# Fused key building in the candidate selection, and counts summed by the comparing instruction, in a 16-image tower on one Trainium2 core

## The chip, the cores and the metric

The kernel runs on one core of one Trainium2 chip. The metric is the device time of one execution in microseconds; a run is one such execution. The engines are PE (matrix multiplication), DVE (vector), ACT (activation functions), POOL (which here only issues indirect gathers) and SP (which issues the plain transfers). They work side by side and wait for each other through semaphores.

## What is computed

Sixteen images of 250 x 64 go through a tower of nine layers to 16 x 242 x 64. Two layers matter here. The sixth (`L2_ffn`) is a product-key memory with eight heads: two sets of 64 sub-keys are scored per token and head, the best 16 of each set make candidates, the best 16 candidates are softmaxed, and they gather rows of a table:

```python
scores, idx = jax.lax.top_k(sim, PK_TOPK)
idx1 = idx[1] * NUM_KEYS
index = (idx0[..., :, None] + idx1[..., None, :]).reshape(b, n, HEADS, PK_TOPK * PK_TOPK)
score = (scores[0][..., :, None] + scores[1][..., None, :]).reshape(b, n, HEADS, PK_TOPK * PK_TOPK)
final_scores, pk_idx = jax.lax.top_k(score, FINAL_TOPK)
final_indices = jnp.take_along_axis(index, pk_idx, axis=-1)
final_scores = jax.nn.softmax(final_scores, axis=-1)
```

The last layer (`L3_ffn`) lets only the tokens through an MLP whose weight is among the 120 largest of the 242 of their image:

```python
weights = (jnp.einsum('bsd,do->bso', x, wr) + br)[..., 0]
_, idx = jax.lax.top_k(weights, k)
sel_idx = idx[:, :kk]
```

## The kernel before, in words

Each image's 242 tokens lie as two tiles of 121 partitions. The program is a loop of 19 **turns** (`TURNS`), written out per engine. In turn k the images are staged: image k runs its *front* (layers one to five and the selection of the product-key memory), image k-1 its *dense* heads and gathered rows, image k-2 its heads' attention, and image k-3 its *back* (the last two layers). The back is cut into 18 numbered slots that stand between the steps of the front (`back_vector`, `back_scalar`, `back_tensor`); from turn 16 on there is no front and the slots run alone. All orders are written by hand, one queue per engine.

**The memory layer.** Six of the eight heads gather rows, two are computed densely against the whole table. In a turn DVE runs `pick_vector` (L823) twice, once per token tile. It finds the top 16 of both key sets (`top16`, L796), builds 50 candidates per head with their scores (`cs`, f32) and table rows (`ci`, uint32, by L839), and finds the top 16 candidates by two rounds of MAX8 and MATCH_REPLACE8 (L851, L856), which mark the chosen ones in `cr`. Then it must carry score and row of each chosen candidate in the same order. For that it packs, for 6 heads x 50 candidates = 300 words per token, two 32-bit **keys** (`kbits`): the high one has the candidate's place and the upper 25 bits of its score (L866), the low one the place, the lower 7 bits of the score and the table row (L868, L871, L874). L877 puts the unchosen to zero, MAX8 and MATCH_REPLACE8 (L883, L889, L895) take the 16 largest keys, and L900 to L905 unpack the row (`idxF`) and the score's bits (`sbits`). Two constants, `high_key` and `low_key`, hold place and head.

**Points.** Through the selection `point_vector` (L1217) inserts 40 items of the other images' work at even distances: mostly L1214, the masking of one of 32 dense steps (PE scores it by L1464 and L1465, ACT takes the exponential by L1003, PE ranks it by L1469, DVE masks, and PE multiplies by L1479), and some steps of the heads' attention (L1205, L1209).

**The gathers.** When the second selection is done, PE turns the indices, and DVE copies them (L756; for image 0 L752) into one of two `idxT` buffers. POOL waits for that and issues 182 indirect gathers for the image (L1147), into five slots of 16; the sums over the gathered rows are made by PE (L1174) and kept by ACT (L1187, L1195) while the next two turns run.

**The ranking of the last layer.** Slots 16 and 17 of the back call `cap_vector` (L1362), once per token tile. `b_sm[:, 0]` holds all 242 weights of the image in every partition. The call takes the token's own weight by a product with the constant `own` and a reduction (L1366, L1368, into `cnt`), marks the equal weights that stand earlier (L1370), adds the larger ones (L1373), and sums that into the token's rank (L1376). Each step waits for the one before on the semaphore `s_dve`. L1350 makes the mask from the counts, L1353 and L1358 add the MLP's output (PE L1658). In a turn with a front, slot 16 stands between L469 and L474 of the causal attention, slot 17 behind L403 and before the first MAX8 of the selection (L799), which waits for ACT's copy of the scores (L979).

## Time and profile before

| | us |
|---|---|
| median of 3 runs (lowest, highest) | 3949.89 (3946.77, 3961.48) |
| profiled execution, its own time | 3957.14 |
| its span, first to last instruction | 3955.3 |
| busy in it: PE | 2923.7 |
| DVE | 2637.3 |
| ACT | 1362.6 |
| POOL | 2789.5 |
| granted TensorE clock, mean | 0.73 |

Busy times of engines overlap, so they don't add up to the span. A turn takes some 230 us; the first three (0 to 2) and the last three carry only part of the work. The profile names instructions by engine, line, and tiles written and read; "idle before" is the time in which the engine had nothing to do in front of an instruction, and the name behind the arrow is what ended it. The chain of waits follows the end of the program back, at each step to what released it. On DVE an instruction may start while the one before is still running, so durations of neighbours overlap; what one of them adds is the distance of their starts, or its share of the chain.

### The profile page before, as it was taken

Reading aid. Unit: us, or ns where it says so; the run is one execution under the profiler, and the core shown is the slowest. Engines: PE = TensorE matmul, PEld = TensorE weight load, DVE = VectorE, ACT = ScalarE, POOL = GpSimd, SP = SyncE. Lnnn points to the kernel's source line nnn. Section 1 sums busy time; section 2 is a strip of 40 time slices with the busy share of each in tenths; the row PEclk is TensorE's granted clock in tenths of the full one; section 3 lists DMA queues with packets and bytes.
Section 4 is the critical chain, followed back from the end, with each engine's and each line's share of the span. In section 5 each row is a group of like instructions: output and inputs, shape, how many; then the busy total and the mean of one; then the engine's idle time right before and its main releaser. Section 6 shows DMA issues by size and latency. Waiting matters only on the chain.

```text
span 3955.3 us, 54188 instructions
## 1 busy us (share of the span) xinstructions
PE 2923.7 (74%) x16742; PEld 1735.7 (44%) x16742; DVE 2637.3 (67%) x12757; ACT 1362.6 (34%) x3554; POOL 2789.5 (71%) x2916
## 2 busy tenths in 40 slices
PE   5267678787778878787787878788777778777744
PEld 3133344453544435454453545445354444444533
DVE  4667657686776768677676867767686876767322
ACT  2122233333424333242433324243343424333422
POOL 0277677777777777777777777777777777777771
PEclk6568668696867869586786958668696877869855
DMA  3022223232322323232232323222232322223320
GB/s 83 14 60 84 63 69 86 55 95 60 86 69 70 86 53 94 60 86 69 70 85 54 95 60 86 68 70 85 53 95 60 86 70 74 75 58 90 86 54 10
DMA packets 123561, 279.33 MB, mean 71 GB/s; under 512 B 53676, under 2 KB 55724, under 8 KB 122886
## 3 DMA queue, kind: packets, MB, share of 16 engines
q0 software_dynamic: 93184, 191.03, 18.4%
q1 hardware_dynamic: 30086, 84.84, 6.7%
q8 instruction: 132, 2.16, 0.2%
q14 instruction: 159, 1.30, 0.1%
HBM read 274.68 MB, written 0.99 MB: 70 GB/s over the span
## 4 chain that ended last, share of the span: by engine, by line
PE 44%; DVE 40%; ACT 10%; issue 4%; POOL 2%; DMA 0%; SPq 0%; POOLq 0%; DVEq 0%; ACTq 0%
PE psum L1174 6%; PE psum L1479 4%; DVE lw L612 4%; DVE kvn L618 4%; DVE qT L1214 3%; PE psum L1108 2%; DVE cr L856 2%; DVE lw L808 2%; DVE kT L1214 2%; DVE i L804 2%; PE psum L461 2%; POOL rowbuf L1147 2%; DVE prT L1248 2%; DVE bv L851 2%; PE psum L1469 2%
## 5 line engine op out<-in xcount | busy, mean ns | idle before, releaser
L1147 POOL DMA_INDIRECT rowbuf<-table,idxT x2912 | 2789.3, 958 | 1081.5 <-issue 883.7
L1469 PE MATMUL psum<-ranks,half_sb 128*128 128x484 f16 x512 | 202.7, 396 | 259.7 <-DVE kT L1214 127.1
L1214 DVE SCALAR_TENSOR_TENSOR qT<-psum,actT 128x484 f32<-128x484 f32 x256 | 167.3, 653 | 212.3 <-ACT actT L1003 212.2
L1479 PE MATMUL psum<-qT,ring 128*128 128x242 f32 x1024 | 280.6, 400 | 0.0
L1479 PE MATMUL psum<-kT,ring 128*128 128x242 f32 x1024 | 264.9, 382 | 0.0
L1066 PE MATMUL psum<-latt,yT 64*121 64x512 f32 x512 | 220.3, 877 | 48.7 <-DVE lw L612 47.6
L1469 PEld LDWEIGHTS psum<-ranks,half_sb 128*128 128x128 f16 x512 | 50.6, 99 | 445.0 <-DVE qT L1214 253.6
L1003 ACT ACTIVATE sm<-psum 128x484 f32<-128x484 f32 x256 | 147.7, 577 | 249.9 <-PE psum L1465 249.9
L1174 PE MATMUL psum<-rowbuf,wmain 128*32 128x128 f32 x4608 | 212.7, 343 | 24.8 <-DMA rowbuf<-table,idxT 24.8
L1479 PEld LDWEIGHTS psum<-qT,ring 128*128 128x128 f32 x1024 | 219.9, 215 | 19.7 <-issue 2.2
L1464 PE MATMUL psum<-score_hi,half_sb 128*128 128x484 f16 x512 | 202.1, 395 | 31.2 <-ACT actT L1003 28.8
L1479 PEld LDWEIGHTS psum<-kT,ring 128*128 128x128 f32 x1024 | 200.1, 197 | 30.8 <-issue 4.6
L1003 ACT ACTIVATE actT<-psum 128x484 f32<-128x484 f32 x256 | 146.9, 574 | 184.1 <-PE psum L1465 183.9
L1465 PE MATMUL psum<-score_lo,half_sb 128*128 128x484 f16 x512 | 200.8, 392 | 0.0
L409 ACT ACTIVATE std<-mv,eps 121x2 f32<-121x2 f32 x112 | 33.0, 294 | 465.3 <-DVE mv L393 464.6
L1174 PEld LDWEIGHTS psum<-rowbuf,wmain 128*32 128x32 f32 x4608 | 154.9, 136 | 57.9 <-DMA rowbuf<-table,idxT 25.4
L1214 DVE SCALAR_TENSOR_TENSOR kT<-psum,sm 128x484 f32<-128x484 f32 x256 | 166.3, 649 | 14.6 <-ACT sm L1003 13.9
L612 DVE TENSOR_TENSOR lw<-psum,sc 121x512 f32<-121x512 f32 x256 | 159.6, 682 | 8.0 <-PE psum L1066 5.4
L422 PE MATMUL psum<-const_sb,y 121*64 121x121 f32 x192 | 59.5, 412 | 142.7 <-DVE y L403 142.5
L1066 PEld LDWEIGHTS psum<-latt,yT 64*121 64x121 f32 x512 | 90.8, 247 | 160.5 <-DVE lw L612 131.4
L618 DVE TENSOR_REDUCE kvn<-lw 121x32 f32<-121x2048 f32 x64 | 146.3, 2286 | 2.2
L1187 ACT ACTIVATE kvT<-psum 128x32 f32<-128x32 f32 (+2 forms) x224 | 43.4, 211 | 263.0 <-PE psum L1174 257.8
(365 smaller groups left out, 6374.7 us busy)
## 6 DMA issues: line engine op xcount, KB each, us to landing
ring<-blocks SPq DMA_DIRECT2D x128, 512.0 KB
rowbuf<-table,idxT POOLq DMA_INDIRECT x2912
xwin<-x SPq DMA_DIRECT2D x32, 272.2 KB
xT_sb<-xT SPq DMA_DIRECT2D x32, 62.5 KB
const_sb<-const SPq DMA_DIRECT2D x1, 1227.0 KB
half_sb<-half SPq DMA_DIRECT2D x1, 1182.0 KB, 21.4
rowbuf<-lattice SPq DMA_DIRECT2D x1, 1024.0 KB, 14.0
out<-h SPq DMA_DIRECT2D x16, 60.5 KB
```

Source lines behind the costliest of these rows:

```text
L461: last = nc.tensor.transpose(bank[0:P, slot(j, t):slot(j, t) + P], pr[:, i, t * T + j * P:t * T + (j + 1) * P], K("ident")[:, 0:P])
L612: nc.vector.tensor_tensor(lw[:, n % 4].rearrange("p (d e) -> p d e", d=8), ps[(0, 1, 2, 4)[n % 4]][0:P, :].rearrange("p (d e) -> p d e", d=8),
L618: nc.vector.tensor_reduce(kvn[:, t, 32 * (c // 4):32 * (c // 4) + 32], lw[:].rearrange("p b (d e) -> p (b d) e", d=8), AX.X, ALU.add).then ...
L1003: nc.scalar.activation(expd[j % 2], ps[4][:, 0:DENSE * T], ACT.Exp, scale=1.0 / SCALE).then_inc(s_d_exp, 1)
L1066: nc.tensor.matmul(ps[(0, 1, 2, 4)[n % 4]][0:P, :], yT2[own, tile(t)], latt[own, 512 * (c // 2):512 * (c // 2) + 512], start=True, stop=Tr ...
L1147: pool.indirect_dma_start(rowbuf[:, n % SLOTS, i], None, table, bass.IndirectOffsetOnAxis(ap=idxT[b % 2][:, at:at + 1], axis=0))\
L1174: last = nc.tensor.matmul(ps[7][32 * g:32 * g + 32, 0:128], weights_of(b, u * GROUP + i), rowbuf[:, (b * UNITS + u) % SLOTS, i], start=a == 0,
L1214: nc.vector.scalar_tensor_tensor(masked[j % 2], ps[5][:, 0:DENSE * T], 64.0, expd[j % 2], ALU.is_gt, ALU.mult)\
L1464: nc.tensor.matmul(ps[4][:, 0:DENSE * T], half_of("sel", 128 * j), score_hi[:], start=True, stop=False)
L1465: nc.tensor.matmul(ps[4][:, 0:DENSE * T], half_of("sel", 128 * j), score_lo[:], start=False, stop=True)\
L1469: nc.tensor.matmul(ps[5][:, 0:DENSE * T], half_of("sel", 128 * j), ranks[:], start=True, stop=True)\
L1479: last = nc.tensor.matmul(ps[6][:, h * T:h * T + T], ring[:, load % RING, n % LOAD, h], masked[j % 2][:, h * T:h * T + T], start=j == 0 an ...
```

## The change

It has two parts. In the selection, the constant `low_key` and the low key's layout are shifted: the score's 7 bits now stand lowest and the table row above them, so that the row is shifted and joined with the constant in one instruction, and the score's bits are masked and joined with that in a second one; a third instruction goes. After the selection the unpacking is changed to that layout. In the ranking, the product with `own` writes its sum (`accum_out`) into `cnt` itself, and so does the comparison that counts the larger weights; the two reductions go, and with each one wait.

```diff
--- before.py
+++ after.py
@@ -865,13 +865,11 @@
             high, low = (K(name).bitcast(u32).rearrange("p (h n) -> p h n", h=GATHERED) for name in ("high_key", "low_key"))
             nc.vector.scalar_tensor_tensor(kbits[:, 0], bits, 7, high, ALU.logical_shift_right, ALU.bitwise_or)\
                 .then_inc(s_dve, seen.one())
-            nc.vector.tensor_scalar(kbits[:, 1], bits, 127, 15, ALU.bitwise_and, ALU.logical_shift_left)\
-                .then_inc(s_dve, seen.one())
             own = ci[:, 0:GATHERED]
-            nc.vector.tensor_tensor(own, own, low, ALU.bitwise_or).then_inc(s_dve, seen.one())
+            nc.vector.scalar_tensor_tensor(own, own, 7, low, ALU.logical_shift_left, ALU.bitwise_or).then_inc(s_dve, seen.one())
             point_vector(dve, seen)
             dve.wait_ge(s_dve, seen.steps)
-            nc.vector.tensor_tensor(kbits[:, 1], kbits[:, 1], own, ALU.bitwise_or).then_inc(s_dve, seen.one())
+            nc.vector.scalar_tensor_tensor(kbits[:, 1], bits, 127, own, ALU.bitwise_and, ALU.bitwise_or).then_inc(s_dve, seen.one())
             dve.wait_ge(s_dve, seen.steps)
             for m in range(2):
                 nc.vector.scalar_tensor_tensor(key[:, m], cr[:, 0:GATHERED], -1.0e38, key[:, m], ALU.is_lt, ALU.mult)\
@@ -897,9 +895,10 @@
                         point_vector(dve, seen)
             dve.wait_ge(s_dve, seen.steps)
             upper, lower = best[:, 0].bitcast(u32), best[:, 1].bitcast(u32)
-            nc.vector.tensor_scalar(idxF[:].rearrange("p (h k) -> p h k", h=GATHERED), lower, ROWS_BITS - 1, None, ALU.bitwise_and)\
+            nc.vector.tensor_scalar(idxF[:].rearrange("p (h k) -> p h k", h=GATHERED), lower, 7, ROWS_BITS - 1,
+                                    ALU.logical_shift_right, ALU.bitwise_and)\
                 .then_inc(s_dve, seen.one())
-            nc.vector.tensor_scalar(sbits[:], lower, 15, 127, ALU.logical_shift_right, ALU.bitwise_and)\
+            nc.vector.tensor_scalar(sbits[:], lower, 127, None, ALU.bitwise_and)\
                 .then_inc(s_dve, seen.one())
             dve.wait_ge(s_dve, seen.steps)
             nc.vector.scalar_tensor_tensor(sbits[:], upper, 7, sbits[:], ALU.logical_shift_left, ALU.bitwise_or)\
@@ -1363,17 +1362,14 @@
 
             own = K("own")[:, t * T:(t + 1) * T]
             tri = K("tri")[:, t * T:(t + 1) * T]
-            nc.vector.tensor_tensor(b_sm[:, 1], b_sm[:, 0], own, ALU.mult).then_inc(s_dve, seen.one())
-            dve.wait_ge(s_dve, seen.steps)
-            nc.vector.tensor_reduce(cnt[:, t:t + 1], b_sm[:, 1], AX.X, ALU.add).then_inc(s_dve, seen.one())
+            nc.vector.scalar_tensor_tensor(b_sm[:, 1], b_sm[:, 0], 1.0, own, ALU.mult, ALU.mult, accum_out=cnt[:, t:t + 1])\
+                .then_inc(s_dve, seen.one())
             dve.wait_ge(s_dve, seen.steps)
             nc.vector.scalar_tensor_tensor(b_sm[:, 1], b_sm[:, 0], cnt[:, t:t + 1], tri, ALU.is_equal, ALU.mult)\
                 .then_inc(s_dve, seen.one())
             dve.wait_ge(s_dve, seen.steps)
-            nc.vector.scalar_tensor_tensor(b_sm[:, 1], b_sm[:, 0], cnt[:, t:t + 1], b_sm[:, 1], ALU.is_gt, ALU.add)\
-                .then_inc(s_dve, seen.one())
-            dve.wait_ge(s_dve, seen.steps)
-            nc.vector.tensor_reduce(cnt[:, 2 + t:3 + t], b_sm[:, 1], AX.X, ALU.add).then_inc(s_dve, seen.one())
+            nc.vector.scalar_tensor_tensor(b_sm[:, 1], b_sm[:, 0], cnt[:, t:t + 1], b_sm[:, 1], ALU.is_gt, ALU.add,
+                                           accum_out=cnt[:, 2 + t:3 + t]).then_inc(s_dve, seen.one())
             dve.wait_ge(s_dve, seen.steps)
 
         def heads_scalar(act, seen, b):
@@ -1857,7 +1853,7 @@
     const = pack(CONST, 128, {
         "ident": np.eye(128), "causal": np.where(j <= i, 0.0, MASKED)[:P, :P], "tri": tiles((j < i) * 1.0),
         "own": tiles((i == j) * 1.0), "high_key": np.broadcast_to(np.tile(place, GATHERED).view(np.float32), (P, GATHERED * n_cand)),
-        "low_key": np.broadcast_to(np.bitwise_or.outer(np.arange(GATHERED, dtype=np.uint32) * NKV, place).reshape(-1).view(np.float32),
+        "low_key": np.broadcast_to(np.bitwise_or.outer(np.arange(GATHERED, dtype=np.uint32) * NKV << 7, place).reshape(-1).view(np.float32),
                                    (P, GATHERED * n_cand)), "cos": cos, "sin": sin,
         "mask1": block(H1, D1) / T, "mask3": np.concatenate([block(H3, D3), np.kron(np.eye(H3), np.ones((D3, 1)))], axis=1),
         "heads": block(H2, PK)[:, ::PK],
```

On DVE the piece of the first selection of image 0 reads so, before (-) and after (+); `lw` is the buffer of the keys, `cs` and `cr` the candidates' scores, `ci` their rows:

```order
-L868 TENSOR_SCALAR lw<-cs 121x300
-L871 TENSOR_TENSOR ci<-ci,const_sb 121x300
-L874 TENSOR_TENSOR lw<-lw,ci 121x300
-L877 SCALAR_TENSOR_TENSOR lw<-cr,lw 121x300 x2
-L883 MAX best<-lw 121x8 x12
+L869 SCALAR_TENSOR_TENSOR ci<-ci,const_sb 121x300
+L872 SCALAR_TENSOR_TENSOR lw<-cs,ci 121x300
+L875 SCALAR_TENSOR_TENSOR lw<-cr,lw 121x300 x2
+L881 MAX best<-lw 121x8 x12
```

Three instructions have become two; the rows behind keep their order under new line numbers. In later turns a dense item (L1214) stands between the two.

Also on DVE, slot 16 in the first turn that has a back; `outT` is the buffer that holds `b_sm`:

```order
-L1345 TENSOR_SCALAR outT<-psum,rows_sb 121x242
-L1366 TENSOR_TENSOR outT<-outT,const_sb 121x242
-L1368 TENSOR_REDUCE cnt<-outT 121x1
-L1370 SCALAR_TENSOR_TENSOR outT<-outT,cnt,const_sb 121x242
-L1373 SCALAR_TENSOR_TENSOR outT<-outT,cnt 121x242
-L1376 TENSOR_REDUCE cnt<-outT 121x1
+L1344 TENSOR_SCALAR outT<-psum,rows_sb 121x242
+L1365 SCALAR_TENSOR_TENSOR outT,cnt<-outT,const_sb 121x242
+L1368 SCALAR_TENSOR_TENSOR outT<-outT,cnt,const_sb 121x242
+L1371 SCALAR_TENSOR_TENSOR outT,cnt<-outT,cnt 121x242
 L474 SCALAR_TENSOR_TENSOR h_3<-psum,rinv,h_3 121x64 x2
```

The reductions are gone, and two of the three remaining instructions write `cnt` as well as `outT`; L474 stands behind them as before.

## Rows read from the trace of the kernel before

**Rows 1.** The page, parts 4 and 5: the chain by engine, and the gathers.

```profile
PE 44%; DVE 40%; ACT 10%; issue 4%; POOL 2%; DMA 0%; SPq 0%; POOLq 0%; DVEq 0%; ACTq 0%
...
L1147 POOL DMA_INDIRECT rowbuf<-table,idxT x2912 | 2789.3, 958 | 1081.5 <-issue 883.7
```

**Rows 2.** Who waited for whom, POOL: us in total, times, longest us.

```profile
POOL rowbuf L1147 <- DVE idxT L756: 25.3, 6, 13.6
```

**Rows 3.** Stretches between index copies: engines busy, granted clock, DMA share, GB/s.

```profile
2488.70:2721.10 232.40, 181.57 (x1038) 107.54 (x1037) 164.26 (x798) 83.55 (x217) 174.93 (x182) 0.74 0.27 74
...
3406.00:3635.50 229.50, 177.93 (x1038) 105.34 (x1037) 163.70 (x798) 83.24 (x217) 174.03 (x183) 0.76 0.26 72
```

**Rows 4.** Instructions in order of time, POOL: start, us, [idle before <-releaser].

```profile
414.16 0.95 POOL L1147 DMA_INDIRECT rowbuf<-table,idxT  x1 [13.58 <-DVE idxT L756]
...
1552.75 1.72 POOL L1147 DMA_INDIRECT rowbuf<-table,idxT  x1 [0.30 <-issue]
...
2721.90 0.96 POOL L1147 DMA_INDIRECT rowbuf<-table,idxT  x1 [2.35 <-DVE idxT L756]
...
3641.75 1.48 POOL L1147 DMA_INDIRECT rowbuf<-table,idxT  x1 [0.30 <-issue]
...
3870.23 0.94 POOL L1147 DMA_INDIRECT rowbuf<-table,idxT  x1 [0.30 <-issue]
```

**Rows 5.** Line L756: ns min/median/max, first and last start in us.

```profile
L756 DVE CAST idxT<-psum x15: 334/348/349, 413.0 to 3635.2; 128x182 uint32<-128x182 f32 x15
```

**Rows 6.** Groups by form, DVE: busy us, mean ns of one, idle before.

```profile
L866 DVE SCALAR_TENSOR_TENSOR lw<-cs,const_sb 121x300 uint32<-121x300 uint32 x32 | 14.9, 466 | 0.0
...
L871 DVE TENSOR_TENSOR ci<-ci,const_sb 121x300 uint32<-121x300 uint32 x32 | 14.7, 460 | 0.0
...
L868 DVE TENSOR_SCALAR lw<-cs 121x300 uint32<-121x300 uint32 x32 | 11.0, 344 | 0.0
...
L905 DVE SCALAR_TENSOR_TENSOR sbits<-best,sbits 121x96 uint32<-121x96 uint32 x32 | 8.3, 259 | 1.1
```

**Rows 7.** The chain in order of time, one selection: start us, us, what.

```profile
1553.04 0.23 DVE lw L868
...
1555.04 0.58 DVE qT L1214
...
1555.67 0.38 PE psum L1469
```

**Rows 8.** Who waited for whom, DVE: us in total, times, longest us.

```profile
DVE qT L1214 <- ACT actT L1003: 212.2, 113, 4.5
...
DVE v L799 <- ACT pks_all L979: 45.3, 16, 4.5
```

**Rows 9.** Instructions in order of time, slot 16 of one turn, then the end.

```profile
1455.57 0.47 DVE L474 SCALAR_TENSOR_TENSOR h<-psum,rinv,h 121x64 f32<-121x64 f32 x2 [1.31 <-PE psum L499]
...
3947.53 0.41 DVE L1366 TENSOR_TENSOR outT<-outT,const_sb 121x242 f32<-121x242 f32 x1
...
3948.42 0.47 DVE L1370 SCALAR_TENSOR_TENSOR outT<-outT,cnt,const_sb 121x242 f32<-121x242 f32 x1
...
3948.93 0.47 DVE L1373 SCALAR_TENSOR_TENSOR outT<-outT,cnt 121x242 f32<-121x242 f32 x1
3949.43 0.41 DVE L1376 TENSOR_REDUCE cnt<-outT 121x1 f32<-121x242 f32 x1
...
3949.51 1.88 PE L1658 MATMUL psum<-w_sb,outT 128*121 128x64 f32 x8 [0.91 <-ACT outT L1441]
3949.87 0.41 DVE L1366 TENSOR_TENSOR outT<-outT,const_sb 121x242 f32<-121x242 f32 x1
...
3952.21 0.16 DVE L1350 SCALAR_TENSOR_TENSOR cnt<-cnt 121x2 f32<-121x2 f32 x1
3952.28 0.28 DVE L1353 TENSOR_TENSOR v<-psum,rows_sb 121x128 f32<-121x128 f32 x1
```

**Rows 10.** Line L1393, ACT: ns min/median/max, first and last start in us.

```profile
L1393 ACT ACTIVATION_READ_ACCUMULATOR pr<-psum,nmax x256: 192/207/224, 554.3 to 3909.1; 121x1 f32 x128
```

## Prediction

> **What bounds the kernel now.** I read the chain of waits first, then the queue of gathers on POOL, then the turns one by one. The chain that ended last lies on PE and DVE for 84% of the span and on POOL for 2% [rows 1], so at first sight POOL is a bystander. The reader should not stop there. POOL issues 2912 indirect gathers, most of them of 0.94 to 0.95 us [rows 4], 0.958 on average [rows 1]; before each stands a pause of 883.7 / 2912 = 0.30 us in which nothing is waited for [rows 1]. So an image's 182 gathers take about 182 x (0.958 + 0.303) = 229.5 us. After the very first index, all its waits for later ones sum to 25.3 us in six [rows 2]. POOL is as good as full.
>
> The other loop, the chain PE-DVE-ACT of one turn, makes the next image's indices. Between the ends of two index copies lie 229.5 us or less in some turns and up to 232.4 in others [rows 3]. The two loops are nearly equal, and each binds in its part of the run. At image 1 POOL waits 13.58 us for the indices; the other five waits (images 6, 7, 8, 10 and 11) share 25.3 - 13.6 = 11.7 us, 2.35 each, the last of them at 2721.90 us [rows 2, 4]. So **the chain sets the time up to image 11**. After that POOL no longer waits: the indices of image 15 are copied from 3635.2 us on in 0.35 us [rows 5], and POOL takes them up only at 3641.75 us, after its usual pause [rows 4], 6.2 us later. So **POOL sets the time from image 11 to the end of its last gather**, 3870.23 + 0.94 = 3871.2 us [rows 4]; the 84 us behind that are the last image's sums, heads and last layer.
>
> **The change, part by part.**
>
> *Key words.* In each of two candidate selections per turn L868 goes, and L871 and L874 become fused instructions. L866, which has the fused form over the same 121x300 words, takes 466 ns on average, the plain L871 460 [rows 6]: exchanging the form costs 6 ns, which I count as nothing. What goes is L868. DVE starts an instruction before the one ahead is over, so its price is not its 344 ns [rows 6] but what it adds to the row: 0.23 us on the chain [rows 7]. Bounds 0.23 and 0.344; I take 0.25, near the row of the chain. The two instructions after the selection (L900, L902) swap one arithmetic step between them: nothing. No DMA is added or moved, no queue is passed, and the dense item that stands between L871 and L874 keeps its place. The instructions are on the chain: it runs through L868 and on to the item L1214, and PE's L1469 is released by that [rows 7].
>
> So a turn's chain gets 2 x 0.25 = 0.5 us shorter. Up to image 11 that binds: 12 turns, 24 selections, 6.0 us. Does POOL let it through? Image 10 starts 22 x 0.25 = 5.5 us earlier, its 182 gathers take as long as now, and the wait before image 11 shrinks from 2.35 - 0.30 = 2.05 us beyond the pause to 1.55. It stays, so POOL starts image 11 6.0 us earlier. Behind it the chain leads, and the other eight selections are worth nothing.
>
> *Counts.* Each call of the last layer's ranking falls from five instructions to three. At the end of the run a call starts at 3947.53 us and the next at 3949.87 us, 2.34 us; its two fused instructions are each followed by the next after 0.51 and 0.50 us [rows 9]. Three fused ones are 0.51 + 0.51 + 0.50 = 1.52 us, plus twice a price **a** for writing the sum out, which no DVE row shows. Its bounds: nothing, and a whole reduction over the 242 elements again, 0.41 us (L1376); DVE's L1350 over two columns with 0.16 us [rows 9] and ACT's read of its accumulator, 0.207 us [rows 10], lie between. I take 0.16, DVE's own row: 0.50 us saved per call (from 0 to 0.82).
>
> In the thirteen turns that carry the last layer beside a front, this is hidden. The first call stands before L474, which then still waits 1.31 us for PE [rows 9]. The second stands before L799, which waits for ACT's copy of the scores: 45.3 us in 16 waits [rows 8], thus 2.8 us on average. Shorter work in front of a wait for another engine only makes the wait longer; what is late next is the same PE and ACT work as now. Even a cost of up to 1.3 us per call would not show. In the two turns behind the last front POOL is still gathering, so nothing shows there either. The last image's two calls are the end of the program: 1.0 us by my price. But L1353 also needs PE's L1658, which ends at 3949.51 + 1.88 = 3951.39 us, and L1353 now starts at 3952.28 us [rows 9]. At most 0.9 us can be had; I take 0.8.
>
> A rule of the Trainium skill speaks against both parts: "Vector Engine (DVE) Microarchitecture Reference", section "Points that are easy to get wrong", says that the fused form with two SBUF sources wider than bf16 runs at half throughput. The rows differ from it for the form without an output sum (466 against 460 ns for 300 words [rows 6]); for the form with a sum no row here speaks. By it the sum would be that of the fourth rival below.
>
> On the price **a** the Trainium skill, "VectorE: DVE Perf Modes", section "Two Vector instructions with no wait between them", says that an operation that also writes out its accumulator is two instructions. The trace agrees for ACT [rows 10] and shows nothing of it on DVE; by it **a** would not be nothing, and the last image's saving would still be near the 0.8 that PE allows.
>
> *Gathers.* Some gathers are held up: one of 1.72 us instead of 0.95 starts at 1552.75 us [rows 4], where L868 begins at 1553.04 on the chain [rows 7], so it lies over the key building. A run of key instructions that is 0.23 us shorter can hold one up by 0.23 us less: at most 8 x 0.23 = 1.8 us in the stretch that POOL binds, at least nothing. I take nothing and keep 1.8 for the range.
>
> **Sum.** -6.0 - 0.8 = -6.8 us. The profiled execution took 3957.14 us (span 3955.3 and 1.8 around it), which gives 3950.3. The median of the three runs, 3949.89, is 7.25 us below that execution, and the runs differ by 14.7 us among themselves. On the median: **3943 us**, 0.17% less. A measurement of this kernel can tell about 0.5% (20 us) from no change, so this is no change.
>
> **Rivals.**
>
> 1. *POOL binds from image 1 on.* If the turn gets shorter by more than the key words (the counts not being hidden after all), or if more turns have the higher clock, the five later waits vanish: 5 x 2.05 = 10.2 us, with 4 x 0.25 = 1.0 us at image 1 and 0.8 at the end -12.0 us, **3938**. That is the floor, since POOL's 16 x 182 gathers stay. For: only 2 us per waiting turn are missing. Against: the covers of the counts [rows 8, 9].
>
> 2. *The key words are absorbed.* DVE waits 212.2 us in 113 waits for ACT's exponentials of the dense items [rows 8], many inside the selection. If the item behind L874 finds its exponential late, the 0.25 us goes there, and the end alone is left: **3949**. Against: the chain runs through L868 and on to PE's L1469, which that item released [rows 7].
>
> 3. *Slower: the turns lose their clock.* Of the thirteen turns from 641 to 3635 us seven had a granted clock of 0.76 or 0.77 and took 229.5 us at the most, six had 0.74 and took up to 232.4 us [rows 3]: 2.9 us between these two, six times what the change saves. The granted clock is a mean of the levels 1.2 and 2.4 GHz; in a turn of 0.74 PE spent more of it at the lower. PE waits on DVE all through the turn, and the change shifts those waits. If each of the 14 turns from image 1 on took about 232 us, the indices of image 15 would be ready at 412.4 + 14 x (232.0 - 0.5) = 3653.4, where 412.4 is image 1's 414.16 less 0.8 us from copy to start and 1.0 saved. POOL would start on them 12.4 us later than now: with the end +11.6, **3961**. It decides from the point where the chain has lost 6.2 us of lead plus the 8.0 us of 32 selections, five of the seven fast turns. Nothing in the change pushes all turns one way.
>
> 4. *Slower: the fused form at half rate.* 300 words against 96 cost 466 - 259 = 207 ns [rows 6], 1.0 ns per word; half rate would add 0.30 us to each of the two, so a selection would cost 0.61 - 0.25 = 0.36 us more, image 11 would start 24 x 0.36 = 8.6 us later, and the counts would save nothing: **3958**. Against: L866 itself. If only the form with a sum is slow, the end loses its 0.8 us and the time is 3944.
>
> **Chances.** Forecast 0.52, POOL from image 1 on 0.17, absorbed 0.14, clock lost 0.10, half rate 0.04, and 0.03 for something unseen. The likeliest case gives the 3943. The range goes from 3938, less the 1.8 us of the gathers and about 4 us of the runs' own spread, to 3949 with half of that spread, 7 to 8 us: **3932 to 3957**, which leaves out the clock case and the tails. Faster by over 0.5% (below 3930) needs more than the floor gives: 0.06. Slower by over 0.5% (above 3970) needs both slow rivals at once or something unseen: 0.04. Within: 0.90.
>
> **What would show it.** Right: the two fused key instructions at 460 to 475 ns; the chain through each selection 0.2 to 0.3 us shorter; POOL's waits for later indices still there, below 25 us in sum; the last gather some 6 us earlier; L474 and L799 waiting longer by what the counts save. Wrong: POOL waiting only at image 1 (rival 1), turns as long as now at the same clock (rival 2), turns mostly at 0.74 (rival 3), fused instructions at 0.7 us or more (rival 4). The prediction is wrong as a whole if the gathers change their mean of 958 ns by 10 ns or more: over the 5 x 182 = 910 of them from image 11 on that alone moves the end by 9 us.

## The result, and the profile after

The median went from 3958.11 us (3946.77 to 3970.80, 7 runs) to **3933.02 us** (3931.70 to 3936.44, 7 runs): ratio 0.9934, interval 0.9919 to 0.9949. That is 25 us or 0.66% less where 0.2% and "no change" had been forecast; the time lies just inside the range, near its lower end, and that is luck: the forecast starts from the median of three runs of the kernel before, 3949.89, and the seven runs have 3958.11. With the same sums on that base the range would have begun at 3940. The profiled execution of after took 3933.02 us with a span of 3931.2, so 24.1 us less span than the one of before, and its mean clock was 0.734.

The page of after, parts 4 and 5, the rows that answer to [rows 1]:

```profile
POOL 49%; issue 17%; PE 15%; DVE 15%; ACT 4%; DMA 0%; SPq 0%; POOLq 0%; DVEq 0%; ACTq 0%
...
L1146 POOL DMA_INDIRECT rowbuf<-table,idxT x2912 | 2777.6, 954 | 1069.8 <-issue 884.7
```

Who waited for whom, POOL of after (us in total, times, longest), against [rows 2]:

```profile
POOL rowbuf L1146 <- DVE idxT L756: 13.1, 4, 12.2
```

The gathers of after in order of time, against [rows 4]: the first of image 1, the first of image 15, the last.

```profile
412.06 0.94 POOL L1146 DMA_INDIRECT rowbuf<-table,idxT  x1 [12.23 <-DVE idxT L756]
...
3619.97 0.95 POOL L1146 DMA_INDIRECT rowbuf<-table,idxT  x1 [0.30 <-issue]
...
3846.89 0.94 POOL L1146 DMA_INDIRECT rowbuf<-table,idxT  x1 [0.30 <-issue]
```

POOL's gathers, 2% of the chain before, are now 49% of it, and most of the 17% "issue" are the pauses between them. POOL waits for an index in earnest once, 12.23 us at image 1; the five waits of 2.35 us are gone. The other three waits (13.1 us in four, less 12.2) are no longer than the usual pause of 0.30 us; they stand at images 3, 4 and 5, where chain and POOL are level. Behind them the indices run ahead: those of image 15 are copied from 3606.6 us on in 0.35 us, 13 us before POOL takes them up. Between the two profiled executions the 24.1 us are: image 1 starts 414.16 - 412.06 = 2.1 earlier; the five waits, each less the usual pause, give 5 x 2.05 = 10.25; the last gather ends at 3847.83 in place of 3871.17, 23.3 earlier, so that the remaining 11.0 are gathers that became shorter (958 to 954 ns over the 2730 of images 1 to 15: 4 ns x 2730 = 10.9; 1 ns of it is in gathers that nothing holds, as shown below); and the stretch from there to the end falls from 84.1 to 83.4, another 0.75.

Three turns of after, between ends of index copies, columns as in [rows 3] (us, then PE, PE's loads, DVE, ACT and POOL busy, granted clock, DMA share, GB/s):

```profile
869.52:1098.22 228.70, 178.35 (x1038) 105.37 (x1037) 162.44 (x796) 83.22 (x217) 173.24 (x183) 0.76 0.27 75
1326.83:1552.13 225.30, 174.79 (x1038) 104.40 (x1037) 162.09 (x796) 83.26 (x217) 170.45 (x181) 0.77 0.27 75
638.12:869.52 231.40, 182.01 (x1038) 107.68 (x1037) 162.31 (x797) 83.48 (x217) 175.64 (x184) 0.73 0.27 74
```

At nearly equal clock a turn is some 0.5 to 1 us shorter than before (228.70 against 229.50 at 0.76; 231.40 at 0.73 against 232.40 at 0.74). But the mix is another one: of the thirteen turns from image 2's index on, two have a clock below 0.745 where six had, and the mean turn is 228.4 us against 230.4: **2 us, not 0.5**. Some 0.9 us of that are the four turns that changed sides, 4 x 2.9 / 13; the rest lies in turns of nearly equal clock, where the length alone gives 0.5.

The key instructions of after by form (busy us, mean ns of one, idle before), against [rows 6]:

```profile
L875 DVE SCALAR_TENSOR_TENSOR lw<-cr,lw 121x300 f32<-121x300 f32 x64 | 27.3, 467 | 1.1
L872 DVE SCALAR_TENSOR_TENSOR lw<-cs,ci 121x300 uint32<-121x300 uint32 x32 | 14.9, 464 | 0.6
L869 DVE SCALAR_TENSOR_TENSOR ci<-ci,const_sb 121x300 uint32<-121x300 uint32 x32 | 14.8, 464 | 0.0
L866 DVE SCALAR_TENSOR_TENSOR lw<-cs,const_sb 121x300 uint32<-121x300 uint32 x32 | 14.7, 460 | 0.0
```

DVE of after in order of time: slot 16 of one turn, then the second call at the end, against [rows 9].

```profile
1441.56 0.41 DVE L1365 SCALAR_TENSOR_TENSOR outT<-outT,const_sb 121x242 f32<-121x242 f32 x1
1441.89 0.08 DVE L1365 DVE_READ_ACCUMULATOR outT<-outT,const_sb 121x1 f32 x1
1442.01 0.47 DVE L1368 SCALAR_TENSOR_TENSOR outT<-outT,cnt,const_sb 121x242 f32<-121x242 f32 x1
1442.52 0.47 DVE L1371 SCALAR_TENSOR_TENSOR outT<-outT,cnt 121x242 f32<-121x242 f32 x1
1442.91 0.08 DVE L1371 DVE_READ_ACCUMULATOR outT<-outT,cnt 121x1 f32 x1
1445.17 0.47 DVE L474 SCALAR_TENSOR_TENSOR h<-psum,rinv,h 121x64 f32<-121x64 f32 x2 [2.17 <-PE psum L499]
...
3924.23 0.41 DVE L1365 SCALAR_TENSOR_TENSOR outT<-outT,const_sb 121x242 f32<-121x242 f32 x1
...
3925.70 0.41 DVE L1365 SCALAR_TENSOR_TENSOR outT<-outT,const_sb 121x242 f32<-121x242 f32 x1
...
3928.13 0.29 DVE L1352 TENSOR_TENSOR v<-psum,rows_sb 121x128 f32<-121x128 f32 x1 [0.79 <-PE psum L1654]
```

Writing the sum is an instruction of its own, of 0.08 us. A call takes 3925.70 - 3924.23 = 1.47 us in place of 2.34: 0.87 saved, and L474 waits 2.17 us in place of 1.31, 0.86 longer. The end is bound by PE's L1654, as forecast.

### The profile page after: what moved, and what is told of

Same layout as the page of the kernel before. It is cut to its first block, busy times and chain, and to the rows that moved or that the text cites. A ratio compares the mean times of both kernels' runs of the same rounds, so it can differ in the third digit from the quotient of the medians.

```text
span 3931.2 us, 54156 instructions
## 1 busy us (share of the span) xinstructions
PE 2908.4 (74%) x16742; PEld 1729.2 (44%) x16742; DVE 2605.5 (66%) x12725; ACT 1360.1 (35%) x3554; POOL 2777.8 (71%) x2916
## 4 chain that ended last, share of the span: by engine, by line
POOL 49%; issue 17%; PE 15%; DVE 15%; ACT 4%; DMA 0%; SPq 0%; POOLq 0%; DVEq 0%; ACTq 0%
POOL rowbuf L1146 49%; PE psum L1173 2%; DVE lw L612 1%; DVE kvn L618 1%; PE psum L1475 1%; PE psum L1107 1%; DVE qT L1213 1%; DVE cr L856 1%; DVE lw L808 1%; DVE i L804 1%; PE psum L461 1%; DVE kT L1213 1%; DVE bv L851 1%; PE psum L1130 1%; PE psum L436 1%
## 5 line engine op out<-in xcount | busy, mean ns | idle before, releaser
L1146 POOL DMA_INDIRECT rowbuf<-table,idxT x2912 | 2777.6, 954 | 1069.8 <-issue 884.7
```

Source lines behind the costliest of these rows:

```text
L1146: pool.indirect_dma_start(rowbuf[:, n % SLOTS, i], None, table, bass.IndirectOffsetOnAxis(ap=idxT[b % 2][:, at:at + 1], axis=0))\
```

## The experiments

Four questions: which part did it; is POOL the bound now, and was the chain before; why do gathers get shorter; why does a turn gain four times what was removed. In the tables "this" is the median of each kernel with its lowest, highest and number of runs. The kernels ran in four groups, each on one chip with the kernel before beside it, whose median was 3959.06 us beside the first four, then 3952.54, 3958.83 and 3961.08. So times are compared within a group, or as ratios to the kernel before. In the code cuts, the `.then_inc(s_dve, seen.one())` behind an instruction and the waits are left out.

### Which part: keys_only, counts_only

Each part alone, the other as before:

```diff
 keys_only:   after, with before's body of cap_vector
 counts_only: before, with after's body of cap_vector
```

> The changed kernel with the old five-instruction ranking: only the key words are changed. Theory A (the turn's chain fell below POOL's time through the key words alone; the counts are hidden): later index waits of POOL stay gone, and the end is 0.8 us later than in the changed kernel, 3934 us. Theory B (the counts matter too, by the time their two-operand instructions hold gathers up): waits gone, but gathers at 955 to 957 ns instead of 954, so 3937 to 3942. Theory C (the counts shorten the turn too): POOL waits again for some images, above 3942, with a spread of runs above 8 us.

> The kernel before with the three-instruction ranking: only the counts are changed. Theory A: the chain is as before, POOL waits some 10 us in sum beyond image 1, time like before less 0.8, some 3957 on a before of 3958. Theory B: gathers at 955 to 956 ns, so a few us less, 3950 to 3954. Theory C: most of the gain, 3940 or less, and no waits after image 1.

| | this, us | ratio to before |
|---|---|---|
| keys_only | 3931.28 (3927.66 to 3933.88, 6) | 0.9931, 0.9910 to 0.9952 |
| counts_only | 3951.37 (3941.08 to 3966.04, 12) | 0.9980, 0.9963 to 0.9997 |

The key words alone give the whole gain; the counts add nothing to it. Alone they may be worth up to 0.4%, at the edge of what the spread lets one see.

### The removed instruction put back: extra_same, extra_reduce

extra_same is after with L868's instruction in its old place, its result overwritten; extra_reduce has a reduction of 150 words there, of nearly the same length.

```diff
+            nc.vector.tensor_scalar(kbits[:, 1], bits, 127, 15, ALU.bitwise_and, ALU.logical_shift_left)
or
+            nc.vector.tensor_reduce(cnt[:, 6:7], cs[:, 0:3].rearrange("p h n -> p (h n)"), AX.X, ALU.max)
             own = ci[:, 0:GATHERED]
```

> The changed kernel with the removed instruction put back in its old place (same operation, same buffer; its result is overwritten). Turn longer by 2 x 0.23 us again, and the run of key instructions as long as before. Theory A: back to turns as before, POOL waits again, 3950 to 3958. Theory B (what counts is how long instructions hold gathers up, not the turn): gathers 1 to 2 ns longer, 3936 to 3940.

> The changed kernel with a reduction over 150 words (one operand, about 0.31 us, some 0.23 us in the row) where the removed instruction stood. Same length of the turn as the run with the removed instruction put back, but another kind of operand use. Theory A: the same time as that run, 3950 to 3958. Theory B: no longer gathers, the changed kernel's 3933 within 2 us.

| | this, us | ratio to before |
|---|---|---|
| extra_same | 3956.56 (3946.20 to 3965.12, 12) | 0.9999, 0.9983 to 1.0015 |
| extra_reduce | 3935.12 (3929.35 to 3948.43, 8) | 0.9946, 0.9927 to 0.9965 |

Putting one instruction back undoes the whole gain. So the place is right, but not the price: extra_reduce lengthens the run L866 to L874 almost as much (1598 ns against 1608 where no item stands in it, 1380 in after; medians of 17) and keeps most of the gain. The run is counted from the start of L866 to the start of the instruction behind L874. Either the kind of instruction matters, or a few hundredths of a us do.

### Who binds: after_thin, before_thin

Sixteen gathers less in each of images 1 to 14, some 20 us of POOL's time per image, so that the chain alone must set the time.

```diff
+def issued(n):
+    b, u = divmod(n, UNITS)
+    return size(u) - 8 if 1 <= b < B - 1 and u in (8, 9) else size(u)
...
-                for i in range(size(u)):
+                for i in range(issued(n)):
```

> What it leaves out: in images 1 to 14 the units 8 and 9 of POOL's list gather 8 rows each in place of 16, so 16 gathers of about 0.95 us (plus their pauses) less per image, some 20 us of POOL's time per image; the rows that are not fetched hold what an earlier unit left. Nothing of the chain that makes the indices is touched. Theory A (in the changed kernel POOL's gathers set the time from image 1 on, and the chain from index to index runs ahead of them): POOL now waits for every image's index copy, the lead of 12.7 us that the indices had before image 15 becomes gain, and the time falls from 3933 to about 3920. Theory B (the chain still sets the time, and each turn got shorter than the 0.5 us forecast): the time stays within 3 us of 3933.

> The kernel before with the same gathers left out, so its turns alone set its time. Theory A: in the kernel before both were about even (POOL waited in six images and was 6 us behind the indices before image 15), so the time falls by at most 6 us, to 3952 or more beside 3958; against after_thin it is then the difference of the bare chains: 15 turns at some 2 us, 30 us, where the forecast's 0.5 us per turn would make 7. Theory B: POOL's length counts for nothing, the time stays at 3958, and after_thin stands at 3933, 25 us apart.

| | this, us | before beside it |
|---|---|---|
| after_thin | 3925.34 (3921.68 to 3932.71, 6) | 3952.54 (24 runs) |
| before_thin | 3953.07 (3939.59 to 3961.41, 12) | the same; ratio 1.0001, 0.9986 to 1.0015 |

Taking POOL's load away does nothing for the kernel before that could be told from zero (the interval is 6 us to either side): its chain was the bound but for a few us, although POOL was nearly full. The changed chain then stands 8 us below the changed kernel, or 8.7 below split, which ran beside it on the same chip (3934.02, a form of the changed kernel, see the next section): POOL binds there. The bare chains differ by 3953.1 - 3925.3 = 28 us, over 15 turns 1.8 us each. What theory A had called the difference of the chains, 30 us, came out nearly; the 0.5 us per turn of the prediction did not.

### Why gathers got shorter: extra_off, split

extra_off adds three instructions with two operands from SBUF to each call of the counts, where DVE then waits for PE; split issues the dense item between L866 and L869.

```diff
 extra_off, behind the last count of cap_vector:
+            for m in range(3):
+                nc.vector.scalar_tensor_tensor(b_sm[:, 1], b_sm[:, 0], cnt[:, t:t + 1], tri, ALU.is_equal, ALU.mult)
...
 split, behind L866:
+            point_vector(dve, seen)
             own = ci[:, 0:GATHERED]
             nc.vector.scalar_tensor_tensor(own, own, 7, low, ALU.logical_shift_left, ALU.bitwise_or)
-            point_vector(dve, seen)
```

> The changed kernel with three more instructions of 242 words with two operands from SBUF (each a repeat of the tie instruction, 0.48 us) at the end of each of the 32 calls that count the last layer's tokens, where VectorE then waits 2.2 us for TensorE: 46 us more of VectorE's busy time, none of it in the chain from index to index. Theory A1 (gathers are held up by whatever two-operand instruction VectorE has running, and since POOL is the bound, their mean length is the time): the mean of a gather rises from 953.9 by 2 to 4 ns, and the time by 6 to 12 us, to 3939 to 3945, with no wait of POOL for an index. Theory A2 (gathers got shorter for another reason, and only the chain matters): gathers and time stay as they are, 3933 within 3.

> The changed kernel with the dense layers' item (one source in SBUF) issued between the first and the second fused key instruction in place of behind the second: the same instructions, but no run of two back to back of 0.93 us. Theory A1: gathers that fall into this run are held up less, their mean falls by 0.5 to 1.5 ns, the time by 1.5 to 4 us, to about 3930, POOL staying the bound; where no item stands there, a wait of under 0.1 us is bare before the third. Theory A2: no change, 3933 within 2.

extra_off took 3942.84 us (3939.07 to 3946.79, 12), split 3934.02 (3932.64 to 3939.48, 7). extra_off's gathers as a group (busy us, mean ns, idle before, and what ended that):

```profile
L1146 POOL DMA_INDIRECT rowbuf<-table,idxT x2912 | 2786.0, 957 | 1065.8 <-issue 886.4 <-DVE idxT L752 167.6 <-DVE idxT L756 11.0
```

Its added instructions, by form, in the same columns:

```profile
L1375 DVE SCALAR_TENSOR_TENSOR outT<-outT,cnt,const_sb 121x242 f32<-121x242 f32 x96 | 46.1, 480 | 3.4
```

The added 46.1 us of DVE lie outside the chain, and no later index is waited for. A gather takes 957 ns in place of 954, 2786.0 - 2777.6 = 8.4 us of POOL, and the time is 9.8 us above the changed kernel's. That is what theory A1 forecast, but it does not show that the added instructions held gathers up: the middle gather differs as well. The gathers of after and of extra_off (ns shortest/median/longest):

```profile
L1146 POOL DMA_INDIRECT rowbuf<-table,idxT x2912: 940/944/1598, 171.2 to 3846.9; - x195
L1146 POOL DMA_INDIRECT rowbuf<-table,idxT x2912: 943/947/1605, 168.0 to 3851.3; - x195
```

All four kernels of this group (extra_off, split and the two thinned ones), which ran on one chip, have the median 947 ns; the kernel before has 945, and each of the others 944. So the whole 3 ns come with that group, 3 ns x 2730 = 8.2 us, whatever the kernel. What holding adds to a gather is then better read as the mean less the median:

| one execution each | mean, ns | median, ns | difference |
|---|---|---|---|
| before | 958 | 945 | 13 |
| extra_same | 957 | 944 | 13 |
| counts_only | 956 | 944 | 12 |
| keys_only | 955 | 944 | 11 |
| extra_reduce | 955 | 944 | 11 |
| after | 954 | 944 | 10 |
| extra_off | 957 | 947 | 10 |
| split | 954 | 947 | 7 |

The three kernels with L868's instruction have 12 to 13, those without it 11 or less; extra_off has no more than after. So this table speaks for the key instructions and against the far larger amount of DVE work that extra_off added outside the chain. It is one execution of each, though, and red250_thin below has 14 (958 less 944) with nothing but a one-operand reduction added: where the instructions fall against the gathers counts as much. split is a miss in time, nothing gained, though its difference did fall. About 2 us of extra_off's time is the very end, where the last image's six additions are bare, which I had not thought of: from the last gather to the end 85.5 us against 83.4.

What a held gather looks like: POOL of extra_same in order of time, at the two selections of one turn.

```profile
1259.82 0.94 POOL L1148 DMA_INDIRECT rowbuf<-table,idxT  x1 [0.30 <-issue]
...
1310.03 1.69 POOL L1148 DMA_INDIRECT rowbuf<-table,idxT  x1 [0.30 <-issue]
```

DVE of extra_same at the same two places:

```profile
1259.98 0.46 DVE L866 SCALAR_TENSOR_TENSOR lw<-cs,const_sb 121x300 uint32<-121x300 uint32 x1
1260.36 0.54 DVE L868 TENSOR_SCALAR lw<-cs 121x300 uint32<-121x300 uint32 x1
1260.82 0.45 DVE L871 SCALAR_TENSOR_TENSOR ci<-ci,const_sb 121x300 uint32<-121x300 uint32 x1
...
1309.83 0.46 DVE L866 SCALAR_TENSOR_TENSOR lw<-cs,const_sb 121x300 uint32<-121x300 uint32 x1
1310.21 0.30 DVE L868 TENSOR_SCALAR lw<-cs 121x300 uint32<-121x300 uint32 x1
1310.43 0.46 DVE L871 SCALAR_TENSOR_TENSOR ci<-ci,const_sb 121x300 uint32<-121x300 uint32 x1
```

In the second selection the gather starts while L866 runs and takes 1.69 us: it comes through 0.75 us late, about when L871 ends (1310.89). In the first the gather was there before, and L868 is the late one, 0.54 us in place of 0.30, with L871 0.46 us behind it in place of 0.22. The reduction in extra_reduce is never held, and it lets a gather through: one that starts in the first 0.1 us of L866 takes 1.82 to 1.88 us in extra_same and 1.22 to 1.23 in extra_reduce, as here (POOL's row, then DVE's):

```profile
3376.50 1.22 POOL L1148 DMA_INDIRECT rowbuf<-table,idxT  x1 [0.30 <-issue]
...
3376.44 0.46 DVE L866 SCALAR_TENSOR_TENSOR lw<-cs,const_sb 121x300 uint32<-121x300 uint32 x1
3376.82 0.30 DVE L868 TENSOR_REDUCE cnt<-cs 121x1 f32<-121x150 f32 x1
3377.04 0.46 DVE L871 SCALAR_TENSOR_TENSOR ci<-ci,const_sb 121x300 uint32<-121x300 uint32 x1
```

The reduction's line there (ns shortest/median/longest):

```profile
L868 DVE TENSOR_REDUCE cnt<-cs x32: 295/301/312, 160.6 to 3609.0; 121x1 f32<-121x150 f32 x32
```

The same line in extra_same:

```profile
L868 DVE TENSOR_SCALAR lw<-cs x32: 302/314/537, 157.8 to 3620.9; 121x300 uint32<-121x300 uint32 x32
```

The Trainium skill, "SBUF — State Buffer", section "Who interferes with whom", describes such a pair: a tensor_scalar in a two-port mode and a GpSimd instruction block each other, whoever comes first, and a reduction on trn2 does not. The rows agree with all three (1.88 against 1.22 us, 0.54 against 0.30 us, at most 312 ns); that L868 runs in such a mode no row shows. The kind of instruction thus matters in two ways, for the gathers and for its own length, but neither explains 20 us: over 32 selections the run L866 to L874 takes 8.3 us longer in extra_same than in after, and 6.9 us longer in extra_reduce.

### Length or kind, without POOL: same_thin, reduce_thin, late_thin, reduce4_thin

The two additions, a late one (ahead of the unpacking) and four reductions in a row, all in the thinned kernel.

```diff
 late_thin:
+            nc.vector.tensor_reduce(cnt[:, 6:7], cs[:, 0:3].rearrange("p h n -> p (h n)"), AX.X, ALU.max)
             upper, lower = best[:, 0].bitcast(u32), best[:, 1].bitcast(u32)
```

> The thinned form of the changed kernel (16 gathers fewer in images 1 to 14, as before, so that the chain alone sets its time; 3925 without an addition) with the removed key instruction L868 back in its old place, its result overwritten: 0.23 us more in each of the two selections of a turn. Theory L (the chain's length counts as the trace shows it, 30 x 0.23 = 7 us): 3932. Theory C (0.23 us more per selection puts the turns into other kinds of granted clock, whatever instruction it is): about 3950, as the thinned kernel before. Theory K (this instruction costs something beside its duration): 3950 here too, but not in the next two.

> The thinned changed kernel with a reduction over 150 words at the same place, which lengthens the start-to-start time from the first key instruction to the third by 0.22 us as L868 does (1598 against 1608 ns, from 1380) and takes one operand. Theory L: 3932. Theory C: about 3950. Theory K: 3926 to 3932.

> The thinned changed kernel with the same reduction later in the selection, behind the last maxima and ahead of the instructions that unpack them, some 0.25 to 0.3 us more per selection. Theory L: 3933. Theory C: about 3950, since only the length counts. Theory K: 3926 to 3933.

> The thinned changed kernel with four such reductions, one after the other, at the first place: 4 x 0.30 us of which 0.08 is hidden, some 1.1 to 1.2 us more per selection. Theory L (and K): 30 x 1.15 = 35 us, 3960. Theory C: not on that line: the turns go through the kinds of clock, and the time is 15 us or more off it, on either side.

Results stand in the table below. No theory holds for all. These four ran in one group, and against late_thin, the fastest of them, same_thin costs 26 us, reduce_thin, nearly its equal in length, 12, and four reductions 74 where their length gives 37.

### Step or line: four doses at one place

The thinned kernel with one reduction over 50 x k words in L868's place, k = 1, 2, 5 and 8.

```diff
+            nc.vector.tensor_reduce(cnt[:, 6:7], cs[:, 0:k].rearrange("p h n -> p (h n)"), AX.X, ALU.max)
```

> The thinned changed kernel with a reduction over 50 words at the place of the removed instruction: some 0.11 us more per selection, 0.23 per turn. Measured so far at 0, 0.45, 0.53 and some 2.3 us more per turn: 3925, 3938, 3952 and 4000. Theory L (15 turns, each longer by what is added): 3925 + 3.4 = 3928 to 3929. Theory C (nothing but the length itself until the first selection's last part crosses the place where TensorE's clock falls, then a step of over a us per turn): 3924 to 3931 as well. Rival to both, a straight line through the four measured points (2.2 us of time per 0.07 us of turn, 30 us per us and turn): 3932 to 3933.

> The same with 100 words, some 0.165 us per selection, 0.33 per turn. Theory L: 3930. Theory C: at or just ahead of the step, 3926 to 3936. Straight line: 3935 to 3936.

> The same with 250 words, some 0.32 us per selection, 0.65 per turn. Theory L: 3935. Theory C: beyond the step, 3950 to 3956, the stretch from the first key instruction to the first indices at clock 0.90 in half of the turns or more. Straight line: 3945.

> The same with 400 words, some 0.48 us per selection, 0.96 per turn. Theory L: 3939. Theory C: beyond the step and before another, 3953 to 3962. Straight line: 3954.

Added is the mean over 32 selections from the start of the first key instruction to that of the third, against after_thin; 30 x that is what the length alone gives.

| | added, us | this, us | over after_thin | by length | ratio to before |
|---|---|---|---|---|---|
| after_thin | 0 | 3925.34 (3921.68 to 3932.71, 6) | | | 0.9933 |
| red50_thin | 0.11 | 3930.47 (3927.33 to 3939.46, 6) | 5 | 3 | 0.9931 |
| red100_thin | 0.16 | 3935.44 (3928.40 to 3960.26, 12) | 10 | 5 | 0.9941 |
| reduce_thin | 0.21 | 3937.99 (3935.71 to 3943.60, 6) | 13 | 6 | 0.9946 |
| same_thin | 0.27 | 3951.67 (3931.83 to 3962.25, 12) | 26 | 8 | 0.9979 |
| red250_thin | 0.32 | 3959.19 (3946.66 to 3967.25, 12) | 34 | 10 | 0.9998 |
| red400_thin | 0.47 | 3940.85 (3928.64 to 3950.78, 8) | 16 | 14 | 0.9954 |
| reduce4_thin | 1.24 | 3999.69 (3976.24 to 4011.58, 6) | 74 | 37 | 1.0104 |
| late_thin | elsewhere | 3925.62 (3922.70 to 3927.38, 6) | 0 | | 0.9916 |

after_thin ran in another group than the rest, beside a kernel before that took 6 to 9 us less. By the ratios, red50_thin, red100_thin, reduce_thin and red400_thin lie no further above it than their length gives; same_thin, red250_thin and reduce4_thin lie far above by either column.

**The time is not even monotone in the length of the chain**: 250 words are 18 us slower than 400, in one group. Theory C had a step after 0.5 us per turn and a flat top behind it; red250_thin lies behind the step, but the flat top fell with red400_thin. Kinds apart (same_thin and reduce_thin), one and the same instruction does this, so a price per instruction can't be the cause. The granted clock shows where the time goes. red250_thin: the stretch from the first key instruction of a turn to its first indices, in two turns; the first part of a turn; and that turn whole:

```profile
2196.26:2212.32 16.06, 13.44 (x102) 8.88 (x103) 12.51 (x68) 6.20 (x17) 12.10 (x14) 1.00 0.36 104
3118.23:3135.45 17.22, 14.77 (x102) 9.78 (x103) 12.60 (x67) 6.19 (x17) 13.21 (x14) 0.90 0.35 103
2947.24:2966.47 19.23, 16.08 (x80) 7.61 (x78) 11.56 (x28) 4.79 (x9) 14.50 (x14) 0.73 0.17 45
2947.24:3179.32 232.08, 181.21 (x1038) 107.51 (x1037) 162.85 (x798) 83.50 (x217) 159.58 (x166) 0.74 0.25 69
```

red400_thin: the first part of a turn, the turn whole, and the turn before it:

```profile
3160.56:3176.91 16.35, 12.48 (x80) 6.47 (x78) 11.57 (x29) 4.67 (x9) 12.22 (x12) 1.00 0.16 45
3160.56:3390.22 229.66, 178.19 (x1038) 105.14 (x1037) 163.19 (x799) 83.52 (x217) 158.81 (x166) 0.76 0.25 70
2929.23:3160.56 231.33, 180.84 (x1038) 107.24 (x1037) 162.95 (x799) 83.55 (x217) 158.79 (x166) 0.74 0.25 69
```

The stretch with 102 matmuls takes 16.06 us at 1.00 or 17.22 at 0.90, and the one with 80 takes 16.35 at 1.00 or 19.23 at 0.73, with PE busy 12.48 or 16.08 us of it: a stretch of mean clock below 1.00 spent part of it at 1.2 GHz in place of 2.4. From image 2's index on, nine of red250_thin's thirteen turns have a clock below 0.745, the last five of them within 0.1 us of 232.1 us; in red400_thin it is four of thirteen, most of its turns alternating between 229.3 and 231.3. In after_thin it is two, in before_thin eight. Over after_thin, late_thin and the six kernels with one addition, the profiled execution ends the later the more such turns it has: 3922 to 3923 us with one or two, 3931 with three, 3936 with four, 3944 with six, 3954 to 3959 with seven to nine. (before_thin, with eight and 3942 us, is off this line, since it also has two turns of 225.3 us; in reduce4_thin the length itself adds more.) So the length of a turn goes with its clock, from 225 us at 0.77 or 0.78 to 231 or 232 at 0.73 or 0.74, and the doses differ in how many turns of either sort they have. The length added does not fix that alone: the twelve runs of red100_thin, one and the same kernel, go from 3928.40 to 3960.26 us. What decides it, inside the chip, no run here shows; nor was it tried to hold the clock up by other matmuls, so that the clock is the cause of the longer turns is read from these rows, and not shown by a run that changes the clock alone.

## Why the prediction was wrong

- **The failed step is the size of a turn's gain**, "a turn's chain gets 2 x 0.25 = 0.5 us shorter", taken as the whole of it. The term itself is right: L866 to L874 falls from 1609 to 1380 ns without an item and from 2056 to 1828 with one (medians), 0.23 us, or 0.26 on the mean, since L868 was sometimes held. But the 0.5 us were put on top of turns whose clock stayed as it was. The thinned pair gives 1.8 us per turn, over three times that, and the rows put most of the surplus where the granted clock is lower. Rival 3 had the right mechanism, two kinds of turn 2.9 us apart, with the wrong sign; "nothing in the change pushes all turns one way" was an argument from ignorance: more turns at the higher clock stood only as a clause of rival 1, and should have been a case of its own, with 6 slow turns x 2.9 = 17 us.
- **"Does POOL let it through? ... It stays"** failed with it. The wait before image 11 left 1.55 us of room by the forecast; turns 2 us shorter use that up at once. Rival 1 came true, no index is late behind image 1, for the reason that it named second (more turns at the higher clock), not for counts that show.
- **Gathers, "I take nothing and keep 1.8"**: they gave 11 us between the two profiles, in a term sized by one stretch of eight selections. Of the 4 ns per gather, 1 is in the median (945 to 944) and owes nothing to holding; the other 3, some 8 us, are less holding. The kernels with L868 have more of it than those without, but the shifted places of the other instructions move it as much, so how the 3 ns divide stays open. This is one reason why the floor of rival 1, 3938, was undercut by 5 us; and the closing sentence on the mean of 958 ns asked for 10 ns where 4 were enough once POOL binds behind image 1.
- **Right**: the counts. Their price **a** was 0.08 us of an instruction that hides under the next wait, at the low end of the bounds; the calls are hidden in the turns and the end gave 0.75 of 0.8. The Trainium skill, "VectorE: DVE Perf Modes", section "Two Vector instructions with no wait between them", is borne out: the accumulator is read by a second instruction.
- **Right**: rival 4 is refuted. Both fused key instructions take 464 ns, the two with a sum 0.41 and 0.47 us for 242 words, as the plain ones [rows 6, 9]; the half rate of the Trainium skill's "Vector Engine (DVE) Microarchitecture Reference", section "Points that are easy to get wrong", does not appear.
- No version beats the changed kernel: keys_only equals it within the spread, and what is left is POOL's 182 gathers of an image, some 8 us as after or split stands above after_thin.

## What to carry to other kernels

When two loops of nearly equal length run beside each other, find out which binds by thinning one of them, before and after; a queue that looks full (POOL here) may cost nothing until the other loop gets shorter. A cut in the chain of a kernel whose TensorE clock changes inside each turn is not worth its length: give the turn's clock kinds as bounds on both sides, and measure a few added doses before believing any one timing. Where POOL gathers, look which DVE instructions run at the start of a long gather; and before a mean is explained, look whether the median moved with it, and whether both kernels ran on the same chip.

## What was not expected of the hardware

- The time falls by 18 us when a one-operand instruction in the chain gets 0.15 us longer (red250_thin to red400_thin, run side by side).
- A gather of 0.94 us takes up to 1.88 us when it starts in the run L866, L868, L871 of extra_same, and L868 of 0.30 us takes 0.54 behind a gather that was there first; a reduction of 0.30 us in its place stays within 17 ns and lets the gather through after 1.22 us.
- An unheld gather takes 944 ns in some groups of runs and 947 in another, on another chip; over 2912 of them that is 8 us.
- DVE reads its accumulator in an instruction of 0.08 us.
